# A two-layer decoder on one core: input in halves, slot weights in pieces, products in parts of the array, last two stages as one program

**Profile.** One profiled execution on the slowest core, in us unless ns is written; L12 is line 12 of the kernel. 1 busy time (PEld: TensorE's weight loads), 2 busy tenths in 40 slices (PEclk: granted clock), 3 DMA queues, 4 the chain that ended last, 5 costly groups with the idle time before them and its releaser, 6 DMA issues. The chain is left out here.

```text
span 957.3 us, 16603 instructions
## 1 busy us (share of the span) xinstructions
PE 867.5 (91%) x5403; PEld 733.9 (77%) x5406; DVE 714.8 (75%) x1182; ACT 572.9 (60%) x1379; POOL 515.7 (54%) x405
## 2 busy tenths in 40 slices
PE   3899999999996787999999999999999855999697
PEld 2788988898896565788888888888888743777586
DVE  5768777786878896888888888888888845667823
ACT  3676767757663465576777777777777542555321
POOL 2676667656656003476666666666676536543400
PEclk9999999999997999999999999999999966999799
DMA  9110011011000001010000101010100002000001
GB/s 302 60 45 4 40 44 44 0 44 44 12 1 1 0 1 55 1 56 1 25 31 0 55 0 55 0 55 0 55 0 12 1 0 97 1 0 2 0 1 45
DMA packets 9206, 28.45 MB, mean 30 GB/s; under 512 B 1585, under 2 KB 6257, under 8 KB 6865
## 3 DMA queue, kind: packets, MB, share of 16 engines
q1 hardware_dynamic: 9168, 27.98, 8.4%
HBM read 26.93 MB, written 1.05 MB: 29 GB/s over the span
## 5 line engine op out<-in xcount | busy, mean ns | idle before, releaser
L155 PE MATMUL bank<-xT_hi,a_w_hi 128*128 128x512 f32 x256 | 112.5, 440 | 3.4 <-DVE xT_lo L146 3.4
L155 PE MATMUL bank<-xT_lo,a_w_hi 128*128 128x512 f32 x256 | 102.5, 401 | 0.0
L155 PE MATMUL bank<-xT_hi,a_w_lo 128*128 128x512 f32 x256 | 102.5, 401 | 0.0
L1144 POOL TENSOR_TENSOR a_swapped<-a_swapped,rope 128x512 f32<-128x512 f32 x64 | 88.0, 1396 | 10.5 <-ACT a_swapped L1217 10.5
L155 PE MATMUL bank<-a_w_hi,xT_hi 128*128 128x256 f32 (+1 forms) x256 | 91.9, 359 | 1.7 <-DVE a_qT L1338 1.1
L404 POOL TENSOR_TENSOR a_swapped<-a_swapped,rope 128x512 f32<-128x512 f32 x32 | 49.0, 1532 | 76.1 <-ACT a_swapped L507 76.1
L155 PE MATMUL bank<-a_w_lo,xT_hi 128*128 128x256 f32 (+1 forms) x256 | 86.4, 337 | 0.0
L155 PE MATMUL bank<-a_w_hi,xT_lo 128*128 128x256 f32 (+1 forms) x256 | 86.4, 337 | 0.0
L1125 POOL TENSOR_TENSOR a_w_lo<-a_w_raw,a_w_hi 128x512 fp32r<-128x512 f32 (+1 forms) x30 | 48.0, 1602 | 30.8 <-ACT a_w_hi L1210 30.8
L116 POOL TENSOR_TENSOR ln_rstd<-ln_var_eps,ln_power 128x4 f32<-128x4 f32 x12 | 13.2, 1106 | 88.9 <-DVE ln_var_eps L110 79.5
L155 PEld LDWEIGHTS bank<-xT_hi,a_w_hi 128*128 128x128 f32 x256 | 49.3, 193 | 14.8 <-DVE a_qT L1338 4.4
(11 more groups left out here) (237 smaller groups left out, 2875.8 us busy)
## 6 DMA issues: line engine op xcount, KB each, us to landing
a_w_raw<-in_w SPq DMA_DIRECT2D x8, 1280.0 KB, 5.5
a_w_raw<-in_w SPq DMA_DIRECT2D x8, 1024.0 KB, 4.8
x_ffn_w<-in_ffn_w SPq DMA_DIRECT2D x2, 1024.0 KB, 10.3
x<-in_x SPq DMA_DIRECT2D x1, 1024.0 KB, 5.7
ctx<-in_ctx SPq DMA_DIRECT2D x1, 1024.0 KB, 17.5
out<-x SPq DMA_DIRECT2D x1, 1024.0 KB, 4.5
f_gate_int<-in_ffn_gate SPq DMA_DIRECT2D x1, 704.0 KB, 4.2
f_up_int<-in_ffn_up SPq DMA_DIRECT2D x1, 704.0 KB, 5.6
```

What stands on the lines that cost most here:

```text
L155: last = pe.matmul(out, w, x, start=(kts[0] == 0 and i == 0), stop=(kts[-1] == KT - 1 and i == len(passes) - 1))
L1144: pool.tensor_tensor(sw, sw, rope1[:, 1:2, :].to_broadcast([128, HB, S]), ALU.mult).then_inc(sine_done, 1)
```

**Old kernel.**

| | before |
|---|---|
| median of three runs | 962.76 us |
| profiled execution, its own time | 959.09 us |
| its span | 957.3 us |
| PE busy | 867.5 us (91%) |
| PE weight loads busy | 733.9 us (77%) |
| VectorE (DVE) busy | 714.8 us (75%) |
| ScalarE (ACT) busy | 572.9 us (60%) |
| GpSimd (POOL) busy | 515.7 us (54%) |
| mean granted TensorE clock | 0.962 |

**Reference program.**

```python
# layer 0: attention with 16 heads (q, k of 64 + 64 with rotation, v of 128)
scores = g * sem_scores + (1.0 - g) * geo_scores
out = einsum('bhqk,bhkd->bqhd', softmax(causal(scores)), v).reshape(b, sl, H * DV) @ wo

# layer 1: slot attention, 16 heads, M = 64 slots (q, k after rotation)
s = clip(hs @ Ws1.T @ Ws2.T + bs2, -32, 32)
z = cumlogsumexp(s, axis=2); es = exp(s); enz = exp(-z)
A = where(mask, einsum('bhtd,bhjd->bhtj', q, k) * scale, 0)
ok = enz * einsum('bhtj,bhjm->bhtm', A, es)
qv = softmax(ok)
W2 = where(mask, einsum('bhtm,bhjm->bhtj', qv * enz, es), 0)
o = einsum('bhtj,bhjd->bhtd', W2, v)          # then gated rms norm and Wo

# layer 1: causal cross attention, 16 heads of 16
attn = softmax(where(causal, einsum('bhqd,bhkd->bhqk', qh, kh) / sqrt(hd), -10000))
out = einsum('bhqk,bhkd->bhqd', attn, vh)     # vh: the context

# layer 1: feed forward, 256 -> 704 -> 256, integer weights with scales
h = silu(x @ Wgate.T) * (x @ Wup.T);  y = h @ Wdown.T
```

**Modification.**

- The input and the first weights come in halves; the constant of the normalization is set by a memset, not loaded; the masks are made later.
- The conversion of the first slot weights (four high parts, three low parts) is cut into eight pieces, one for each pair of heads of semantic attention, in place of all of it at the end of that stage.
- `out_of_slots` takes both row halves in turn, batch by batch.
- In cross attention the values (32 columns: 16, a one, zeros) are stationary and the probabilities move; the four heads of a group go to four quarters of 32 partitions of the output. The result is copied by ScalarE and transposed back, four transposes per batch.
- Cross attention, SwiGLU and the store are one block. The first half's normalization for SwiGLU is made in the last steps of cross attention, and the output goes out in four parts.

```diff
-                    sp.dma_start(x[:, :, :], a["x"].rearrange("b t d -> t b d")).then_inc(x_in, 16)
-                    sp.dma_start(w_raw[:, :], a["w0"][0]).then_inc(w_in, 16)
-                    for t, n in ((ident, "ident"), (mask_f, "mask"), (mask_t, "mask_t"), (rope0, "rope0"),
-                                 (rope1, "rope1"), (norm.power, "power")):
+                    sp.dma_start(x[:, 0:HB, :], a["x"][0:HB].rearrange("b t d -> t b d")).then_inc(x_in[0], 16)
+                    sp.dma_start(ident[:, :], a["ident"]).then_inc(ident_in, 16)
+                    sp.dma_start(w_raw[:, 0:1024], a["w0"][0][:, 0:1024]).then_inc(w_half_in, 16)
+                    sp.dma_start(x[:, HB:B, :], a["x"][HB:B].rearrange("b t d -> t b d")).then_inc(x_in[1], 16)
+                    sp.dma_start(w_raw[:, 1024:2048], a["w0"][0][:, 1024:2048]).then_inc(w_in, 16)
+                    for t, n in ((rope0, "rope0"), (mask_f, "mask"), (mask_t, "mask_t"), (rope1, "rope1"), (head_rows, "head_rows")):
...
+                    pool.memset(norm.power[:, :], -0.5).then_inc(power_set, 1)
...
-                    def slot_high():
-
+                    def slot_high(p):
+
+                        last = isinstance(p, int) and p == PAIRS - 1
                         pool.wait_ge(slot_w_in, 16)
-                        for i in range(4):
-                            pool.tensor_copy(slot_part(kept["w_hi"], i), slot_part(kept["w_raw"], i)).then_inc(slot_hi_done, 1)
...
+                        cols, rows = bass.ds(p * 256, 256), bass.ds(p * 64 + 2048, 64)
+                        pool.tensor_copy(kept["w_hi"][:, cols], kept["w_raw"][:, cols]).then_inc(slot_piece, 1)
+                        done = pool.tensor_copy(kept["w_hi"][:, rows], kept["w_raw"][:, rows])
+                        done.then_inc(slot_hi_done, 4) if last else done.then_inc(slot_piece, 1)
...
+                        cols, rows = bass.ds(p * 128, 128), bass.ds(p * 64 + 2048, 64)
+                        pool.tensor_tensor(kept["w_lo"][:, cols], kept["w_raw"][:, cols], kept["w_hi"][:, cols].bitcast(F32), ALU.subtract).then_inc(slot_piece, 1)
...
-                        if attn and not proj:
-                            slot_high()
                         if proj and c == 0:
                             split_low(V)
+                        if c == 0 and not is_first(p, c):
+                            slot_high(p - 1)
...
+                        if c == 0 and not is_first(p, c):
+                            slot_low(p - 1)
                     over_three(pool, PAIRS, step)
                     norm.pool(pool, 1, 0)
-                    slot_low()
...
-                        def out_of_slots(e):
+                        def out_of_slots():
+
                             hold(pe, qz_evac, p, 1, c - 1, 0)
                             hold(pe, esT_ready, p, 1, c - 1, 0)
-                            hold(pe, a_evac, p, 4, c - 1, e)
-                            rows = slice(e * M, (e + 1) * M)
+                            hold(pe, a_evac, p, 4, c - 1, 1)
                             for b in range(HB):
                                 cols = slice(b * S, (b + 1) * S)
-                                last = pe.matmul(AA[e][:, cols], esT[h][rows, cols], qzT[rows, cols], start=True, stop=True)
-                            last.then_inc(a_full, 1)
+                                for e in range(2):
+                                    rows = slice(e * M, (e + 1) * M)
+                                    last = pe.matmul(AA[e][:, cols], esT[h][rows, cols], qzT[rows, cols], start=True, stop=True)
+                                    if b == HB - 1:
+                                        last.then_inc(a_full, 1)
...
-                                at = (g * GH + h) * (HD + 1)
-                                last = pe.matmul(OO[o % 2][:, at:at + HD + 1], probsT[g % 2][:, h * S:(h + 1) * S],
-                                                 values[o % 2][:, g * GH + h, :], start=True, stop=True)
...
+                                last = pe.matmul(OO[o % 2][h * VW:(h + 1) * VW, g * S:(g + 1) * S], values[o % 2][:, g * GH + h, :],
+                                                 probsT[g % 2][:, h * S:(h + 1) * S], start=True, stop=True)
...
+                        def turn_mixed():
+
+                            hold(pe, mix_evac, p, 1, c - 1, 0)
+                            for g in range(GROUPS):
+                                t = pe.transpose(OO[1 - c][:, g * S:(g + 1) * S], mixedT[:, g * S:(g + 1) * S], ident[:, :])
+                            t.then_inc(mix_turned, 1)
+                        if not begin:
+                            pe.wait_ge(shifted, GROUPS * B)
+                            norm.tensor(pe, 5, 0, first=0)
...
+                            if unit == GROUPS - 1 and finishes(p, c):
+                                hold(act, part_mixed, p, GROUPS, c - 1, GROUPS - 1)
+                                hold(act, mix_turned, p, 1, c - 2, 0)
+                                act.activation(mixedT[:, :], OO[1 - c][:, :], ACT.Copy).then_inc(mix_evac, 1)
...
+                            if not begin and unit == 0:
+                                norm.scalar(act, 3, 0, first=0)
+                                act.activation(gate[0][:, 0:1], s_in["gate"][:, 0:1], ACT.Silu)
...
+                        if isinstance(p, int) and (p, c) == (B // 2 - 1, 1):
+                            norm.vector_apply(dve, 5, 0)
                         if not begin:
-                            norm.vector_apply(dve, 5, 0)
+                            norm.vector_low(dve, 2, 0, first=0)
...
-                        if isinstance(p, int) and (p, c) == (B // 2 - 1, 1):
+                        if isinstance(p, int) and (p, c) == (B // 2 - 1, 0):
                             dve.wait_ge(finish_chain, 3 * HB)
                             norm.vector_stats(dve, 5, 0)
...
-PHASES = ["semantic_attention", "cross_and_ternary", "slot_attention", "causal_cross", "swiglu", "store"]
+PHASES = ["semantic_attention", "cross_and_ternary", "slot_attention", "causal_cross_and_swiglu"]
```

More of the change, by code:

```diff
@@ L185, in decoder @@
         const_in = sem("const_in")
-        x_in = sem("x_in")
+        x_in = [sem(f"x{half}_in") for half in range(2)]
+        ident_in = sem("ident_in")
         ctx_in = sem("ctx_in")
         const_ready = sem("const_ready")
+        power_set = sem("power_set")
+        w_half_in = sem("a0_w_half_in")
         def masks(dve):
-            dve.wait_ge(const_in, 6 * 16)
+            dve.wait_ge(ident_in, 16)
+            dve.wait_ge(const_in, 5 * 16)
             dve.tensor_copy(ident_h[:, :], ident[:, :]).then_inc(const_ready, 1)
@@ L619, in step @@
                             rotate(1)
+                            if is_first(p, c):
+                                masks(dve)
                             add_sine(1)
@@ L1710, in causal_cross @@
             keys = [[sb(f"keys{i}{kt}", [128, 8, S]) for kt in range(KT)] for i in range(2)]
-            values = [sb(f"values{i}", [128, H, HD + 1]) for i in range(2)]
+            VW = 32
+            values = [sb(f"values{i}", [128, H, VW]) for i in range(2)]
+            mixedT = sb("mixedT", [128, GROUPS * S])
             probs = [sb(f"probs{i}", [128, GH, S]) for i in range(GROUPS)]
@@ L1731, in causal_cross @@
             part_mixed = sem("x1_mixed")
+            mix_evac = sem("x1_mix_evac")
+            mix_turned = sem("x1_mix_turned")
             finish_chain = sem("x1_finish")
+            sb = tensors(st, "f1_")
+            names = ("gate", "up")
+            w_hi, w_lo, s_in = ({n: kept[k.format(n)] for n in names} for k in ("{}_hi", "{}_lo", "s_{}"))
+            d_w = kept["d_w"]
+            gate = [sb(f"gate_act{i}", [128, HN]) for i in range(2)]
+            hidden = [sb(f"hidden{i}", [128, HN]) for i in range(2)]
+            hidden_hi = sb("hidden_hi", [128, len(HC), HN], F32R)
+            hidden_lo = sb("hidden_lo", [128, len(HC), HN], F32R)
+            d_hi = sb("down_w_hi", [128, len(HC), D], F32R)
+            d_lo = sb("down_w_lo", [128, len(HC), D], F32R)
+            PROJ, YY = [banks[2:4], banks[0:2]], banks[4:8]
+            projected = sem("f1_projected")
+            silu_done = sem("f1_silu")
+            gated = sem("f1_gated")
+            hidden_high = sem("f1_hidden_hi")
+            hidden_low = sem("f1_hidden_lo")
+            down_high = sem("f1_down_hi")
+            down_low = sem("f1_down_lo")
+            downed = sem("f1_downed")
+            summed = sem("f1_summed")
+            added = sem("f1_added")
+            stored = sem("stored")
+            units = [(c, m) for c in range(2) for m in range(len(HC))]
             MATRICES = (((0, 1), "gate"), ((B // 2 - 1, 1), "up"))
@@ L1774, in _ @@
                     sp.dma_start(kept["d_scale"][:, :], a["s_down"].unsqueeze(0).to_broadcast([128, D])).then_inc(ffn1_down_in, 16)
+                    for j in range(B // 2):
```

(63 more changed lines are left out.)

178 lines of the change are left out of this document (44 added, 134 removed).

**Estimate beforehand.** TensorE was taken to set the pace for most of the span (91% busy), with gaps at the start and between stages. Savings of 5, 4, 13, 12 net, 11 and 2 us sum to 47, so 916 us, range 902 to 934.

**Outcome.** Change in run time: -2.3%.

The changed kernel takes 937.48 us, the median of four runs (936.47 to 938.09), against 961.52 us of before, the median of four runs (957.75 to 964.05): a ratio of 0.9769, 95% interval 0.9749 to 0.979. The ratios in this document are estimates over the single runs and differ by up to 0.2% from the quotient of the two medians, here 0.975. The change makes the kernel faster by 24 us, half of the 47 us that were forecast, and the time lies above the range of 902 to 934 us.

A forecast was written before the change was run, and what follows sets the result against it.

The forecast's parts named there:

- Start: Kernel start: with half the input, half the weights and a memset constant, first projection near 13.5 us, 5 us less.
- Slot weights in pieces: Between 290 and 310 us: conversions filling POOL there move into the loop, where POOL has room; 4 us less.
- Slot products in alternating halves: Slot loop: alternate row halves let two passes run at once, about 0.85 us times 16 steps, 13 us less.
- Stationary values in cross attention: Cross attention: narrow passes 0.35 instead of 0.96 us, 19 us less; added transposes 5 and lag 2 back, net 12.
- The last boundary: Ahead of the last stage: normalization moves beneath cross attention, with its wait, barrier and low clock; 11 us less.
- Store in four parts: End of the kernel: the output store in four parts; 2 us less.
- The strongest way to the other side: Array parts not side by side, transposes cost 5 us, POOL's pieces stall PE 3 us per pair: 967 us, no gain.

**Why the prediction was wrong.**

The direction was right, and the size by half: 916 us were forecast, from 47 us of savings, and 24 us came (937.48 us). The main cause of what was gained is the slot products. With them put back to one row half at a time, the stretch from the first to the last of them is 9.4 us longer (378.4 against 369.0 us) and the kernel took 942.67 us, 5 to 6 us more; the rest of the 9.4 us is missing from that total through stretches of the same code, 1.6 us ahead of the slot products and 2.7 us where the granted clock was higher. Between the two traces, 21.4 us apart, the other parts are the start (3.4 us still there at the end of the first stage), 2.9 us from there to the first slot product, the stationary values in cross attention (4.6 us in their stretch), the merged last stages up to the first activation (3.2 us) and the store in parts (2.5 us); 4.1 us were lost again inside the last stage, and 0.5 us behind the slot products.

The main cause of the shortfall is the last boundary. Making one program of the last stages was to give 11 us; it gave 3.2 us and took 4.1 us back. Cross attention gave 4.6 us for 12 us and the slot products 9.4 us for 13 us. At the boundary and in the slot products the mistake was the same: a saving was taken as gained in full where it uncovered the next wait. In cross attention the durations were taken too far apart.

**Start: the first projection near 13.5 us, 5 us less.** It came at 14.68 us. The mechanism held, but one step was missing: POOL makes the second half's root, which waits for the second half of x, before the low part of the first weights. In the six kernels of the experiments, with the same program up to there, the first projection starts between 13.53 and 14.84 us, in each 4.3 us after that second half has landed (9.27 to 10.57 us).

**Slot weights in pieces: 4 us less.** Some 1.2 us came of it: the stretch from the context's transposes to the first product of the next stage is shorter by that, and no run put the pieces back alone. POOL was indeed busy there, 14.00 us of 20, but an engine's busy time in a gap is no proof that the gap waits for it. TensorE waited 3.9 us for POOL's low part of the output, before and after; the conversions that are gone from there did not stand ahead of that wait.

**Slot products in alternating halves: 13 us less.** 9.4 us came. The pass time itself fell by 1.08 us a step (a step is one pair of heads over half the batch), more than the 0.85 us assumed: passes in the two row halves run side by side, 16 in the 1.09 us of 8. Forecast was that all of this would reach the time. What failed is the step from pass time to loop time. The two old groups each stood in front of an output projection and covered a wait: 0.26 to 0.57 us for POOL's low part of the projection's operand ahead of the first, 0.87 us for DVE's reading of the bank that both projections write ahead of the second. With one group left, the first wait is bare: TensorE's waits on that low part went from 3.0 to 10.2 us. With the single group moved ahead of both projections to cover it, the other showed, 12.2 us in all, and the kernel took 944.2 us. With the group cut in two, one part ahead of each projection, the waits fell to 6.2 us, but the second group cost 0.19 us a step and the time stayed at 937.66 us.

The Trainium skill, page "TensorE: Matmul & The Clock Gate", section "Part 3: Packing small matmuls — row/col tiling", says that products in different row groups of the array run at the same time. The trace agrees: 16 passes in the two halves by turns take 1.09 us, as 8 in one half do (1.08 us).

**Stationary values in cross attention: 19 us less, 7 us given back.** 4.6 us net came. The term was mis-sized on both sides. The prediction took 0.96 us for the old group, its busy time with the overlap into the next instruction; from its start to the next instruction it is 0.81 us. The new one takes 0.36 us, but the transposes in front of it hold TensorE 0.53 us where it was 0.43, so a group of heads gains 0.35 us (2.41 to 2.06 us) and not 0.61, 11 us over 32 groups and not 19. Given back are 0.80 us a batch for copying and turning the result, 6.4 us, near the 7 us that were forecast. With the values moving again the stretch from the first score to the first activation took 88.7 us against 84.1. By the end 3.1 us of the 4.6 are left in the traces, and by the totals (938.3 us, ratio 0.9773, 0.9739 to 0.9808, against 0.9769) none can be told.

**The last boundary: 11 us less.** 3.2 us came up to the first activation (91.9 to 88.7 us with the values moving in both), and 4.1 us went again. Two things failed. First, the work moved beneath cross attention is not free there: its transposes hold TensorE 1.05 us (867.24 to 868.29 us), and in the last steps TensorE waits 2.36 us for a copy of ScalarE behind two evacuations and a table load, and 1.16 us for probabilities that DVE put off for the statistics. The low clock, which was to go with the boundary, stayed in part: it was 0.74 and then 0.50 in the 4 us ahead of the first activation, where it had been 0.50 for 12 us. The 4.33 us that were read for the old normalization were themselves stretched by a product of POOL's that began at the same time (2.88 us). Second, the forecast had nothing for the normalization of the other half of the batch, which had run beneath the stage's first projections without making TensorE wait. With the gap gone it stood on the path: DVE did it before the first gate product, seven microseconds behind the activation. There POOL's casts and its 2.90 us subtraction ran beneath it, its four instructions took 5.43 us, TensorE waited 2.33 us, and its clock fell to 1.2 GHz for some 3 us. With the slot products put back, TensorE waited 2.73 us there with no such fall, and the stage took 57.6 and not 58.8 us, so about 1.2 us of the 4.1 are the clock; which of the two a kernel gets is not explained. With that normalization behind the first two units of SwiGLU and POOL's split of the weights clear of both normalizations, they took 1.37 and 1.38 us, the last stage 54.6 in place of 58.8 us, and the kernel 932.91 us.

The Trainium skill, page "SBUF — State Buffer", section "Summary: rules for kernel authors", says that when VectorE is in a two-port mode while GpSimd works, the one that issues second is blocked until the first has finished. The trace agrees: the four instructions take 1.37 us alone and 4.51 or 5.43 us beneath POOL's casts and subtraction, and one of them took 3.06 us next to a subtraction of 2.90 us. That they were in a two-port mode is not seen in any row.

**Store in four parts: 2 us less.** 2.5 us came, and this term held: from the start of TensorE's last pass to the end there are 3.6 us (932.28 to 935.9) where there were 6.1 (951.16 to 957.3).

The strongest way to the other side, parts of the array that don't run side by side and pieces that stall TensorE in the loop, did not occur. From 100 to 200 us TensorE is busy 98.38 us, and it was 98.35 before. The 967 us given for it are also some 3 us short by its own terms: 8 stalls of 3 us and 5 us of transposes against savings of 22 us make 970 us.

What stays open: why the granted clock differs between kernels with the same code, 0.80 or 1.00 in the 4 us behind the last slot product and 0.84 or 1.00 in the 10 us behind the first activation, with 1.5 and 1.2 us in the stretches; and the 1.7 us gained between the first product after semantic attention and the first slot product.

**What to carry to other kernels.**

Where short pieces of work stand between others in an engine's order, ask what each of them covers before shortening them: the saving is their time less the waits that they hid. Size an instruction group by its start to the start of the next, not by busy time, when passes overlap. And when a gap is closed, look for what ran in its shadow on other engines, and whether GpSimd's and VectorE's SBUF work now falls together.

**What the runs showed of the hardware that was not expected.**

The same four VectorE instructions (normalization of 128 x 256 f32, SBUF to SBUF) take 1.37 us with GpSimd idle and 4.51 to 5.43 us beneath its casts and its subtraction of 128 x 1280 elements (2.88 to 2.90 us); one of them took 3.06 us. A gate product of 128 x 512, with one operand in a bank, took 0.75 us beneath the same subtraction, as it does elsewhere.

With TensorE idle 2.33 us behind the first activation, its granted clock fell from 1.00 to 0.50 in the changed kernel (0.84 over the first 10 us) and stayed at 1.00 with the slot products put back, where the wait was 2.7 us. The three-pass products of 128 x 512 start 0.43 us apart at the lower level (875.16, 875.59 us) and 0.23 us apart at the higher one (878.31, 878.54 us).

Sixteen passes of 64 rows in alternating halves take 1.09 us to the next instruction and eight take 0.64 us, so a pass adds 0.056 us ((1.09 - 0.64) / 8), and a group's entry and end cost about 0.19 us, an estimate from these two (0.64 - 8 x 0.056).

The first slot product of seven kernels with the same program up to there starts between 386.3 and 391.4 us; 3.8 us of that are there by the first transposes of probabilities (33.0 to 36.8 us). The earliest is the one in which the second half of x landed first (9.27 us), but the other six, with landings between 10.02 and 10.57 us, do not follow in that order.
